# V as the first projection group, token tile by token tile behind layer norm 1, in an eight-core transformer block

## The diff under test

In the first half the order of groups becomes V0, V1, K0, K1 and then Q. For the very first group, `pass_c` runs token tile by token tile (`c_inner`), and before a tile's first matmul a hook does the back of that tile and the front of the next; a V matmul waits for its own tile (`xt_tile`) and not for its block. Evictions of tiles 0 to 7 all go to ScalarE. A third x buffer lies where `k_sb[0]` will be. The second group takes two new weight slots in the upper half of block r2 and slots 0 and 1; later groups have their chunks in slots 2, 3, 0, 1. Of the first four weights, two wait for the x tile 0, two for the x tile 1. The layer norm of tiles 8 to 11 starts at step 134 in place of 80.

```diff
...
            (("r0", R0), ("r1", R1), ("r2", R2), ("kv0", K0), ("kv1", K1))}
     k_sb = [al(f"k_sb{i}", [128, 8 * 1024], BF16, offset=o) for i, o in enumerate((K0, K1))]
     v_sb = [al(f"v_sb{i}", [128, 64 * VN], BF16, offset=o) for i, o in enumerate((V0, V1))]
-    wsl = [al(f"wsl{i}", [128, 4096], BF16, offset=W0 + i * 8 * K) for i in range(4)]
-
-    x1 = [al("x1_0", [128, E], F32, offset=K1), al("x1_1", [128, E], F32, offset=R2)]
+    wsl = [al(f"wsl{i}", [128, 4096], BF16, offset=o) for i, o in enumerate(
+        [W0 + i * 8 * K for i in range(4)] + [R2 + 16 * K, R2 + 24 * K])]
+    x1 = [al(f"x1_{i}", [128, E], F32, offset=o) for i, o in enumerate((K1, R2, K0))]
     xl1 = [al(f"xl1_{i}", [128, E], BF16, offset=V1 + i * 8 * K) for i in range(2)]
     qb = [al(f"qb{i}", [128, 512], BF16, offset=R1 + i * K) for i in range(4)]
...
     XB = {0: "r0", 1: "r1", 2: "r2", 3: "r0"}
     xt_ready = {0: [], 1: [], 2: [], 3: []}
+    xt_tile = {}
     xt_over = {0: [], 1: [], 2: [], 3: []}
-    x1_free = [[], []]
+    x1_free = [[], [], []]
     xl1_free = [[], []]
     xl1_done = {}
     loaded = {}
     def ln1_load(t):
-        xi = t % 2 if t < 8 else 0
+        xi = t % 3 if t < 8 else 0
         loaded[t] = [load("sync", x1[xi][:, c * 1024:(c + 1) * 1024],
                           xin[t * 128:(t + 1) * 128, c * 1024:(c + 1) * 1024],
                           f"x{xi}{c}", x1_free[xi]) for c in range(4)]
     def ln1_front(t):
-        xi = t % 2 if t < 8 else 0
+        xi = t % 3 if t < 8 else 0
         xb, xl = x1[xi], xl1[t % 2]
         bo, c0 = (t % 2) * 48, (t % 4) * 8
         st = None
...
                 ev = dve(f_vcopy(d, src), [tk] + xt_over[tb])
             b.free = [ev]
             xt_ready[tb] = latest(xt_ready[tb], [ev])
+            xt_tile[t] = xt_ready[tb]
             yield 1
         xl1_free[t % 2] = [tk]
...
     for half in range(2):
         kv = [("k", 0), ("k", 1), ("v", 0), ("v", 1)]
         qs = [("q", i) for i in range(8)]
-        groups += [(kind, i, half) for kind, i in (kv + qs if half == 0 else qs + kv)]
+        groups += [(kind, i, half) for kind, i in (kv[2:] + kv[:2] + qs if half == 0 else qs + kv)]
     groups += [("o", i, half) for half in range(2) for i in range(8)]
     groups += [("f", i, half) for half in range(2) for i in range(8)]
...
             return wqk[32 + i * 4 + s]
         return {"v": wv, "o": wout, "f": wffn}[kind][i, s]
+    def slot(g, c):
+        return [[0, 1, 2, 3], [4, 5, 0, 1]][g][c] if g < 2 else (c + 2) % 4
     w_tok = {}
     calls = {}
     step = [0]
...
     def w_load(g, s, free):
         if g >= len(groups):
             return
-        w_tok[g, s] = load("gpsimd", wsl[s][:, :], w_source(g, s), f"w{s}", free)
+        w_tok[g, s] = load("gpsimd", wsl[slot(g, s)][:, :], w_source(g, s), f"w{slot(g, s)}", free)
         if groups[g][0] == "f":
             at(step[0] + 15, lambda: w_sign(g, s))
+    def w_next(g, c, free):
+        for n in (g + 1, g + 2):
+            for d in range(4):
+                if n < len(groups) and (n, d) not in w_tok and slot(n, d) == slot(g, c):
+                    w_load(n, d, free)
+                    return
     def w_sign(g, s):
-        w_tok[g, s] = act(f_act(wsl[s][:, :], wsl[s][:, :], AF.Sign), [w_tok[g, s]])
+        w = wsl[slot(g, s)][:, :]
+        w_tok[g, s] = act(f_act(w, w, AF.Sign), [w_tok[g, s]])
 
     k_ready = {0: [], 1: []}
...
                 w = ()
                 if ec == 0:
                     w = b.free + [w_tok[g, s]] + xt_ready[tb]
-                tk = pe(f_mm(b.f, wsl[s][:, ec * 128:(ec + 1) * 128], x[:, ec * 512:(ec + 1) * 512],
+                tk = pe(f_mm(b.f, wsl[slot(g, s)][:, ec * 128:(ec + 1) * 128], x[:, ec * 512:(ec + 1) * 512],
                              ec == 0, ec == 31), w, sig=(ec == 31))
                 if ec == 19:
                     flush_norms(1)
...
                 if ec % 4 == 3:
                     yield 1
             if tb % 2:
-                w_load(g + 1, s, [tk])
+                w_next(g, s, [tk])
             rope(b, tk, kind, i * 4 + s, tb)
     a_tok = {}
-    def pass_c(g, kind, i, tb, c_inner):
+    def pass_c(g, kind, i, tb, c_inner, before=None):
         x = blk[{"v": XB, "o": AB, "f": FB}[kind][tb]]
         flush_norms()
...
             order = [(c, j) for j in range(4) for c in range(4)]
         for c, j in order:
             b = bs[j]
+            if c == 0 and before:
+                before(tb * 4 + j)
             if kind == "f" and c == 2:
                 out_scale(i, tb, j)
             tk = None
...
                 ec = c * 8 + q
                 w = []
                 if q == 0:
-                    w = [w_tok[g, c]] + (xt_ready[tb] if kind == "v" else a_tok[kind, tb][c])
+                    w = [w_tok[g, c]] + (xt_tile[tb * 4 + j] if kind == "v" else a_tok[kind, tb][c])
                     if c == 0:
                         w = w + b.free
                 tk = pe(f_mm(b.f, x[:, ec * 512 + j * 128:ec * 512 + (j + 1) * 128],
-                             wsl[c][:, q * 512:(q + 1) * 512], ec == 0, ec == 31), w, sig=(q == 7))
+                             wsl[slot(g, c)][:, q * 512:(q + 1) * 512], ec == 0, ec == 31), w, sig=(q == 7))
                 if q == 7:
                     xuse["x" if kind == "v" else kind, tb] = [tk]
                 if q % 4 == 3:
                     yield 1
             if j == 3 and tb % 2:
-                w_load(g + 1, c, [tk])
+                w_next(g, c, [tk])
             if c == 3:
                 {"v": evac_v, "o": evac_o, "f": evac_f}[kind](i, tb, j, b, tk)
...
         for _ in gen:
             pass
-    ln1_load(0)
-    ln1_load(1)
-    for s in range(4):
-        w_load(0, s, [loaded[0][3]] if s else [])
+    for t in range(3):
+        ln1_load(t)
+    for c in range(4):
+        w_load(0, c, [loaded[c // 2][3]])
     ones_in(0)
     load_tables(0, [])
     load_tables(1, [])
-    for t in range(4):
-        run(ln1_front(t))
-        ln1_load(t + 2)
-        run(ln1_back(t, "adad"))
-
-    def ln1_b1():
-        for t in range(4, 8):
-            yield from ln1_front(t)
-            if t + 2 < 8:
-                ln1_load(t + 2)
-            elif t == 6:
-                ln1_load(8)
-            yield from ln1_back(t, "adad")
-        xt_over[2] = x1_free[1]
+    run(ln1_front(0))
+    def next_tile(t):
+        if t + 3 < 8:
+            ln1_load(t + 3)
+        if t == 2:
+            for c in range(2):
+                w_load(1, c, [])
+        run(ln1_back(t, "aaaa"))
+        if t + 1 < 8:
+            run(ln1_front(t + 1))
+    def first_over():
+        xt_over[2] = x1_free[1] + p.now("sT")
+        kv_over[0] = x1_free[2]
+        ln1_load(8)
     def ln1_b2():
         for t in range(8, 12):
...
     LN1 = 10
     sides = [
-        Side("ln1b", ln1_b1(), 0, 30, 4 * LN1),
-        Side("ln1c", ln1_b2(), 80, 640, 4 * LN1),
+        Side("ln1c", ln1_b2(), 134, 640, 4 * LN1),
         Side("ln1d", ln1_b3(), 650, 736, 2 * 6 + 10),
         Side("ln1e", ln1_b4(), 738, 798, 4 * 4 + 2 * 6 + 4),
         Side("att0", attention(0, 64), 802, 1512, att_total((0, 1))),
...
         for n in range(6):
             tail_fetch(n)
+    at(130, first_over)
     at(738, lambda: load_tables(2, p.now("sV")))
     at(770, set_r1)
     at(770, lambda: load_tables(3, p.now("sV")))
...
                 if kind in ("q", "k"):
                     yield from pass_qk(g, kind, i, tb)
                 else:
-                    yield from pass_c(g, kind, i, tb, kind == "f" and i == 7 and tb == 3)
+                    yield from pass_c(g, kind, i, tb, g == 0 or kind == "f" and i == 7 and tb == 3,
+                                      next_tile if g == 0 else None)
     for sd in sides:
         sd.advance(0)
```

## The program it belongs to

```python
x = x + _layernorm(attn(_layernorm(x)))      # layer norm 1 before, layer norm 2 behind
x = x + _layernorm(ffn(_layernorm(x)))       # layer norm 3 before, layer norm 4 behind
# attn: 32 query heads, 8 key/value heads of 128, rope on q and k, causal softmax
qkv = einsum('bse,fe->bsf', x, w_in)         # w_in 6144 x 4096: 4096 q, 1024 k, 1024 v columns
out = einsum('bse,fe->bsf', softmax(q k / sqrt(128)) v, w_out)
# ffn: routing over 8 experts scales the channels in and out of one product with sign(weight)
out = (x * in_scale) @ sign(weight).T * out_scale + bias
```

## Baseline

| | us |
|---|---|
| median of three runs | 4200.76 |
| lowest, highest run | 4198.27, 4228.43 |
| profiled execution, its own time | 4186.63 |
| its span on the slowest core (core 3) | 4184.8 |
| TensorE busy in that span | 3895.5 (93%) |
| VectorE, ScalarE busy | 1736.6, 1524.4 |

### Its profile

How to read it: one execution, slowest core, us unless ns; L and a number is a source line. 1 busy time by engine, 2 the same in 40 slices (tenths; PEclk the granted TensorE clock), 3 DMA queues, 4 the chain that set the end, 5 groups by cost and what they waited for, 6 DMA issues and landing times.

```text
span 4184.8 us, 61634 instructions; the slowest of 8 cores (4163.6 to 4184.8 us)
## 1 busy us (share of the span) xinstructions
PE 3895.5 (93%) x22448; PEld 1901.6 (45%) x22448; DVE 1736.6 (41%) x3300; ACT 1524.4 (36%) x2213; POOL 137.1 (3%) x263
## 2 busy tenths in 40 slices
PE   3899999999999999999999999999998989999992
PEld 2444444455555545555555554444443334344341
DVE  5513555666555531222111112443354656433335
ACT  1110111133333333666666662212233345244343
POOL 0000000000000000000000000000000000000001
PEclk7999999999999999999999999999999999999996
DMA  7345445745443426333232348858566557488759
GB/s 192 83 93 111 86 104 118 153 100 123 90 101 81 90 58 152 96 74 69 65 64 60 69 104 209 194 153 204 110 163 159 129 161 171 94 187 191 171 154 280
DMA packets 174966, 530.01 MB, mean 127 GB/s; under 512 B 19664, under 2 KB 94544, under 8 KB 141904
## 3 DMA queue, kind: packets, MB, share of 16 engines
q0 software_dynamic: 37296, 252.26, 34.0%
q1 hardware_dynamic: 137376, 273.80, 20.8%
HBM read 635.63 MB, written 125.83 MB: 182 GB/s over the span
## 4 chain that ended last, share of the span: by engine, by line
PE 76%; DMA 12%; DVE 6%; issue 3%; ACT 3%; SPq 1%; DVEq 0%; ACTq 0%; POOLq 0%; POOL 0%
PE ps L28 74%; DMA out<-xfc 3%; DMA o<-out2s 3%; PE ps L32 2%; DVE bn L72 2%; DMA x<-xin 2%; ACT pt L36 1%; DMA xtc<-x2s 1%; DMA ys<-yst 1%; DMA out<-xtc 1%; DMA Qs<-qst 1%; DVE yt L48 1%; DVE t L48 1%; SPq L84 1%; DVE yst L48 1%
## 5 line engine op out<-in xcount | busy, mean ns | idle before, releaser
L28 PE MATMUL ps<-wsl,blk_r 128*128 128x512 bf16 x7168 | 1682.7, 382 | 9.8 <-DVE yt L48 9.8
L28 PE MATMUL ps<-blk_r,wsl 128*128 128x512 bf16 x5120 | 1186.7, 380 | 6.0 <-DVE t L48 3.2
L36 ACT ACTIVATE pt<-ps,qmx 128x512 bf16<-128x512 f32 (+3 forms) x1280 | 763.9, 622 | 773.7 <-PE ps L28 765.2
L28 PEld LDWEIGHTS ps<-wsl,blk_r 128*128 128x128 bf16 x7168 | 673.1, 98 | 742.1 <-issue 58.1
L28 PEld LDWEIGHTS ps<-blk_r,wsl 128*128 128x128 bf16 x5120 | 490.5, 98 | 554.1 <-issue 13.9
L28 PE MATMUL ps<-wsl,blk_kv 128*128 128x512 bf16 x2048 | 484.9, 388 | 27.4 <-DVE yt L48 20.2
L28 PE MATMUL ps<-qb,k_sb 128*128 128x512 bf16 (+3 forms) x1280 | 436.7, 347 | 12.5 <-ACT pt L36 11.8
L28 PE MATMUL ps<-v_sb,pt 128*128 128x129 bf16 x4352 | 409.1, 220 | 0.0
L48 DVE TENSOR_TENSOR pt<-pt,tri 128x128 bf16<-128x128 bf16 x512 | 113.5, 224 | 668.2 <-ACT pt L36 661.1
L28 PEld LDWEIGHTS ps<-v_sb,pt 128*128 128x128 bf16 x4352 | 316.6, 98 | 134.5 <-issue 0.6
L28 PEld LDWEIGHTS ps<-wsl,blk_kv 128*128 128x128 bf16 x2048 | 191.4, 99 | 269.2 <-issue 73.4
(11 more groups left out here) (78 smaller groups left out, 1934.0 us busy)
## 6 DMA issues: line engine op xcount, KB each, us to landing
wsl<-wqk POOLq DMA_DIRECT2D x80, 1024.0 KB, 9.8
x<-xin SPq DMA_DIRECT2D x128, 512.0 KB, 9.0
wsl<-wout POOLq DMA_DIRECT2D x64, 1024.0 KB, 9.8
wsl<-wffn POOLq DMA_DIRECT2D x64, 1024.0 KB, 11.6
x2s<-x SPq DMA_DIRECT2D x64, 512.0 KB, 6.4
wsl<-wv POOLq DMA_DIRECT2D x16, 1024.0 KB, 9.3
Qs<-qst SPq DMA_DIRECT2D x128, 128.0 KB, 4.6
qb<-Qs SPq DMA_DIRECT2D x128, 128.0 KB, 2.3
```

Of the source, the lines that this page charges most:

```text
L28: return lambda e: e.matmul(out, lhsT, rhs, start=start, stop=stop)
L36: return lambda e: e.activation(out, in_, func, bias=bias, scale=scale)
```

## On the chip

The edit saved 0.82% of the run time.

| | before | after |
|---|---|---|
| median of 19 runs each, us | 4222.23 | 4176.09 |
| lowest run | 4194.53 | 4166.08 |
| ratio of after to before (95% interval) | | 0.9918 (0.9896 to 0.994) |
| profiled execution, its own time | 4186.63 | 4167.05 |
| its span on the slowest core | 4184.8 | 4165.2 (core 1) |

The medians are of all 19 runs, some of them slowed by a lower granted clock on one die; the ratio and its interval are of the undisturbed runs alone. The ratio is 0.82% off the time: 34 us of 4200, by the interval 25 to 44. In the profiled execution after, cores 0 and 1 were granted 0.81 of full speed from about 67 to 226 us, which cores 2 to 7 and all cores before were not; stage times after are therefore those of cores 2 to 7, and rows are of core 3 in both kernels.

What follows compares the result with a forecast made beforehand. TensorE isn't the limit in the first 150 us, saturated behind it, so earlier work comes off the end. Start 16 us plus K-to-V handover 5.4 us, together about 21 us less: 4179 us, range 4165 to 4195.

Steps and rivals of the forecast that it cites:

- The start: First 150 us: V's first group tile by tile, 256 matmuls done by 149 us, 74 more than the old order, 16 us.
- the first V tile's end: First V tile: begins near 50 us after x tiles and four weights, 32 matmuls on cold TensorE about 14 us, done near 63.
- The loop behind it: Seven later V tiles: transposes, four ScalarE evictions and 32 matmuls, 11.8 us each, 83 us in all.
- 3 us for the clock: Seven later V tiles: a clock under full in the gaps adds perhaps 3 us.
- TensorE's wait for evictions: Each V tile: matmuls wait for four evictions, all on ScalarE, 4 x 1.01 us.
- K's waiting: Old start: the K group needs all four token tiles of a block before its first matmul; 140 matmuls by 140 us.
- The handover from K to V: 200 to 240 us: idle 3.8 us and a dip (162 matmuls in place of 187) vanish, 5.4 us more.
- The rival: First V group: clock 0.50 throughout, 18 us a tile, 20 us lost, 4220 us; chance given only for slower by over 1%, 0.04.

## Looking back

### Why the prediction was right, and where it was too small

The forecast was 21 us less, 4179 us, in a range of 4165 to 4195. The median after is 4176.09 us, and the ratio 0.9918 stands for 34 us (25 to 44). The direction and the place (only the time ahead of the attention) were right; the gain was half as large again. That 4179 lies so near 4176 is luck: 0.9918 of the 4200.76 us that the forecast started from is 4166 us, near the low end of its range.

**The main cause.** TensorE gets its first matmuls earlier: on core 3 by 143 us it had done 153 of the first projection group's 256 before, and 248 after. Its transposes, which feed those matmuls, waited 78.7 us for scaled tiles by 140 us before and 18.1 us after. Two things do about half each of the gain of 95 matmuls, as runs showed. With the order V0, V1, K0, K1, Q alone in the kernel before, it had done 203 on that core, and the attention started 16.1 us earlier (median over the cores): K's rope, about 2.8 us on VectorE per 32 matmuls, no longer delays the statistics of layer norm, and the last of the eight tiles is scaled at 118.70 in place of 128.76 us. When operations of rope's shapes were put back on VectorE in V0, the second V group (V1) was done 11.6 us later, and 13.6 of the 16.1 us were lost again. The rest of the change to the start (tile by tile, a third x buffer, weights behind x) then brought the end of V1 from 210.3 to 201.1 us; with two x buffers in the changed kernel it was 204.9 us, so some 4 of these 9 us are the third buffer's, and what the other 5 belong to was not taken apart.

**The start, forecast 16 us, measured about 21.** The forecast put the first V tile's end at 63 us, because all its matmuls were thought to wait for all four weight slots and then to run cold. In the trace of core 3 they run piece by piece as each slot lands, from 27.4 us on, and eight are left when the last lands: done at 55.7 us. That step failed, by 7 us on this core; over cores 2 to 7 the first tile ends between 55.7 and 63.4 us. The loop behind it was sized about right: 11.8 us a tile and 3 us for the clock were forecast, 86 us for seven tiles. Two tiles took 11.55 us at full clock and five 13.24 us, each with one stretch at half speed, 89 us; the clock cost 8 us in place of 3, and the tiles themselves were a little shorter. TensorE's wait for evictions, 2.7 us a tile, is there as forecast. So on core 3 256 matmuls were done at 145 and not 149 us, when the kernel before had done some 162: 94 x 0.214 = 20 us. By the runs it is 11.6 (rope) and 9.2 (210.3 less 201.1): 20.8.

**The mechanism of the start was only half seen.** The forecast put K's waiting down to its need of four tiles and said nothing of rope on VectorE, the engine that sets when a tile is scaled. The sum held because it was taken from counts of matmuls, which contain that cause unnamed.

**The handover from K to V, forecast 5.4 us, measured 5.6.** The forecast read it from an idle stretch and a dip between 200 and 240 us. With K0 and K1 put back ahead of V1 in the changed kernel, the attention started 5.6 us later, and TensorE waited 4.2 or 4.3 us on every core for the squares that ScalarE makes of K.

**What the forecast left out, about 5 us.** Before, TensorE lost up to 7.5 us on a core near 405 to 420 us (median of eight cores 4.6). On core 3 an x load issued at 380 us ran beside weight loads, stores of Q landed 21.1 us after their issue (median), and VectorE waited 14.4 us for one. The change starts the layer norm of tiles 8 to 11 later, and the wait is gone. Moving that start alone, in the kernel before, took the wait from all cores and made the attention start 6.1 us earlier. The Trainium skill, "DMA: Bandwidth & Descriptors", section "Issuing engines are not separate DMA queues", says that DMAs of all issuing engines run on the same 16 engines and interleave; the traces fit that, with 21.1 us for a store issued behind the x load and beside weight loads, 5.7 us (median) where the x load came behind the weight loads, and 1.7 us at the least.

Together: 20.8 + 5.6 + about 5 is 31 us, and the attention starts 30.7 us earlier. The terms are from different kernels and need not add exactly; that they do so nearly is no more than a sign that no large term is missing.

**The rival** was that the clock stays at half speed through the gaps and a tile takes 18 us. It was put at a loss of 20 us and did not come. On core 3 the granted clock was 0.90 from 78 to 140 us (mean), and no tile took over 13.24 us. Even on core 1, held at 0.81 and with half-speed stretches, tiles came at most 14.4 us apart.

### What to carry to other kernels

When layer norm or another preparation still feeds the first matmuls, start with the product whose evictions load that engine least: here the order of groups alone was worth 16.1 of the 30.7 us, without any finer pipeline. Count what all other engines do for a group, not only what it waits for. A new order also moves later transfers against each other, so look for waits that vanish or appear hundreds of us behind the edit, and read a gain of 1% by stage marks on all cores before trusting the slowest core's time.

### What the runs showed of the hardware

Cores 0 and 1 of the profiled execution after were granted 0.81 of full speed, between TensorE's two levels of 1.2 and 2.4 GHz, from about 67 to 226 us in all but the half-speed stretches, and did 154 matmuls from 160 to 200 us where core 3 did 187. Their attention started at 852 us, 22 us later than on the other six cores. The windows of core 1:

```profile
160.00:200.00 40.00, 40.00 (x154) 16.62 (x153) 0.00 (x0) 2.35 (x4) 0.00 (x0) 0.81 0.41 64
```

The Trainium skill, "TensorE: Matmul & The Clock Gate", section "Part 1: The HAM clock gate (the "warmup" mystery)", tells of a limiter at 13/16 that takes a whole die while three or more of its cores run dense matmuls. The level agrees; the extent doesn't, since cores 2 and 3 of that die ran at 1.00 in the same stretch, and cores 0 and 1 came back to 1.00 under the same load. What released it stays open. In the profiled execution of the changed kernel with V0 block by block the level came to pairs of cores as well: cores 6 and 7 had it from 87 us, 0 and 1 from 95 us, 4 and 5 from 2054 us, the two of a pair within 0.3 us of each other.
